# Three parts of queries and keys in HBM, and three repeating reads in place of one

**Profiler page.** The page is one execution under the profiler, slowest core; times in us unless marked ns, Lnnn a source line. Parts: engine busy times, 40 slices in busy tenths (PEclk is TensorE's granted clock), DMA queues, the critical chain, the costliest instruction groups (busy, mean ns, idle before and its releaser), DMA issues. The chain is left out here.

```text
span 237.7 us, 7497 instructions; the slowest of 8 cores (230.0 to 237.7 us)
## 1 busy us (share of the span) xinstructions
PE 218.8 (92%) x2828; PEld 176.6 (74%) x2828; DVE 159.5 (67%) x412; ACT 134.1 (56%) x300; POOL 60.7 (26%) x107
## 2 busy tenths in 40 slices
PE   6999499899999999999899997999999889989996
PEld 5787397797888857666587764776877677779995
DVE  4875536678979799799924496999549144256472
ACT  3499733444868652853888474969853606243300
POOL 5610225883602452520711840000000020000000
PEclk9999769999999999999999999999999999999999
DMA  5797911472769758777169358500160000000000
GB/s 88 173 199 118 391 47 30 107 169 65 182 160 275 166 168 183 146 232 211 34 187 239 93 176 209 172 3 0 30 243 3 0 3 0 3 0 3 0 0 15
DMA packets 24979, 26.86 MB, mean 113 GB/s; under 512 B 13248, under 2 KB 19136, under 8 KB 24320
## 3 DMA queue, kind: packets, MB, share of 16 engines
q1 hardware_dynamic: 24832, 26.25, 43.3%
q10 hardware_dynamic: 112, 0.13, 0.2%
HBM read 20.02 MB, written 6.36 MB: 111 GB/s over the span
## 5 line engine op out<-in xcount | busy, mean ns | idle before, releaser
L1283 ACT ACTIVATE pt<-bank 128x512 f32<-128x512 f32 x112 | 57.9, 617 | 6.0 <-PE bank L1016 5.8
L1508 DVE TENSOR_REDUCE nm<-bank 128x1 f32<-128x512 f32 x88 | 55.5, 682 | 2.5 <-PE bank L990 2.3
L1016 PE MATMUL bank<-qaf,kaf 112*128 112x128 bf16 x480 | 33.5, 219 | 1.0 <-issue 0.3
L1016 PEld LDWEIGHTS bank<-qaf,kaf 112*128 112x128 bf16 x480 | 28.6, 97 | 6.3 <-issue 2.8
L1034 PE MATMUL bank<-pt,vf 128*32 128x128 f32 x896 | 30.5, 276 | 0.3 <-ACT pt L1283 0.3
L990 PE MATMUL bank<-kaf,qaf 96*128 96x512 bf16 x88 | 24.8, 380 | 1.9 <-issue 1.4
L1034 PEld LDWEIGHTS bank<-pt,vf 128*32 128x32 f32 x896 | 22.7, 109 | 4.3 <-issue 1.2
L1675 POOL TENSOR_TENSOR rstd<-ve,neghalf 128x1 f32<-128x1 f32 x11 | 6.1, 552 | 67.8 <-DVE ve L1337 54.8
L890 PE MATMUL bank<-q_consts 128*128 128x128 f32 x136 | 21.8, 288 | 0.4 <-DMA q_consts<-in_q_consts 0.4
L1511 DVE TENSOR_REDUCE ft<-bank 128x4 f32<-128x512 f32 x32 | 20.2, 683 | 2.3 <-PE bank L996 2.2
L1536 DVE RECIPROCAL rec<-bank 128x8 f32<-128x8 f32 (+1 forms) x20 | 4.4, 220 | 24.2 <-PE bank L1041 23.7
(11 more groups left out here) (192 smaller groups left out, 409.4 us busy)
## 6 DMA issues: line engine op xcount, KB each, us to landing
kaf<-k_parts SPq DMA_DIRECT2D x5, 768.0 KB, 6.1
edge<-in_f_edges SPq DMA_DIRECT2D x6, 384.0 KB, 14.7
wg<-in_moe_gate SPq DMA_DIRECT2D x8, 256.0 KB, 5.1
wu<-in_moe_up SPq DMA_DIRECT2D x8, 256.0 KB, 5.7
edge<-in_moe_down SPq DMA_DIRECT2D x8, 256.0 KB, 4.6
qaf<-q_parts SPq DMA_DIRECT2D x10, 192.0 KB, 4.3
k_parts<-kp SPq DMA_DIRECT2D x5, 384.0 KB, 3.1
k_parts<-kp SPq DMA_DIRECT2D x5, 256.0 KB, 3.7
```

Source lines behind the costliest of these rows:

```text
L1016: last = pe.matmul(bank[:, P * r:P * r + P], kk[0:KROWS, h, P * kt:P * kt + P], q[0:KROWS, h, :], start=True, stop=True)
L1283: act.activation(pt(s_)[:, :, :], bank[:, :].rearrange("p (a t) -> p a t", a=4), ACT.Exp, scale=float(DH[kind]) ** -0.5).then_inc(sems['ex ...
L1508: dve.tensor_reduce(m[:, h:h + 1], bank[:], AX.X, ALU.max, negate=True).then_inc(sems[read(s_)], 1)
```

**Old kernel.**

- time before, median of 3: 238.2 us (237.28 to 240.57)
- the profiled execution: 239.43 us; span of its slowest core, core 0: 237.7 us
- spans of cores 0 to 7: 237.7, 230.0, 231.7, 234.9, 230.0, 232.5, 236.9, 231.9 us
- granted TensorE clock of cores 0 to 7: 0.986, 1.0, 1.0, 0.993, 1.0, 1.0, 0.993, 1.0
- core 0 busy: PE 218.8 us (92%), DVE 159.5, ACT 134.1, POOL 60.7
- core 0 DMA: 24979 packets, 13248 of them under 512 B; 26.86 MB; HBM read 20.02 MB, written 6.36 MB
- issue of q writes (three) and q read, median ns: 377, 377, 474; 326 (ten of each)
- issue of k writes (three) and k read, median ns: 372, 377, 489; 427 (seven of each)
- landing, us from issue: large k writes 4.3 (128 KB), 3.1 (384 KB), 3.7 (256 KB); large k reads 6.1 (768 KB); q writes 2.7, 2.1, 2.2; q reads 4.3 (192 KB)

**Reference program.**

```python
for c in range(6):
    q = ew[c, 0] * (nodes[c - 1] @ We[eq])
    k = ew[c, 1] * (nodes[snode] @ We[ek])
    v = ew[c, 2] * (nodes[in_v] @ We[ev])
    qh = (q @ Wq[c]).reshape(B, S, 8, 16)
    kh = (k @ Wk[c]).reshape(B, S, 8, 16)
    vh = (v @ Wv[c]).reshape(B, S, 8, 16)
    scores = einsum('bqhd,bkhd->bhqk', qh, kh) / 4
    o = einsum('bhqk,bkhd->bqhd', softmax(scores), vh) @ Wo[c]
    nodes[c] = act_w[c] * o + q
```

**Change tried.** The scratch tensors in HBM hold three blocks instead of six. A write is two DMAs instead of three: the high part once it is made, then the middle and low parts. A read is three DMAs instead of one. For queries each of the three reads one part and repeats it to the 48, 32 or 16 partitions that need it, by a source dimension of stride 0; for keys the three read the first three, two and one blocks. The counts of the semaphores follow.

```diff
-            own['SP'] = [('q_out%d' % q_slot(*s_[2:4]), 48) if k == 'qw' else ('q_in%d' % q_slot(*s_[2:4]), 16)]
+            own['SP'] = [('q_out%d' % q_slot(*s_[2:4]), 32) if k == 'qw' else ('q_in%d' % q_slot(*s_[2:4]), 48)]
...
-            own['SP'] = [(k_out(s_[1:]), 48) if k == 'kw' else (k_in(s_[1:]), 16)]
+            own['SP'] = [(k_out(s_[1:]), 32) if k == 'kw' else (k_in(s_[1:]), 48)]
...
-        qd = [nc.dram_tensor(f"q_parts{n}", (6, P, P), bf16, kind="Internal").ap() for n in range(NQF)]
-        kd = nc.dram_tensor("k_parts", (6, P, SQ), bf16, kind="Internal").ap()
+        qd = [nc.dram_tensor(f"q_parts{n}", (3, P, P), bf16, kind="Internal").ap() for n in range(NQF)]
+        kd = nc.dram_tensor("k_parts", (3, P, SQ), bf16, kind="Internal").ap()
...
                     W('q_hi_Pool', made)
-                    sp.dma_start(to[0:3].rearrange("b p t -> p b t"), QP[n][:, 0:1, :].broadcast_to([P, 3, P])).then_inc(sem_, 16)
+                    sp.dma_start(to[0], QP[n][:, 0, :]).then_inc(sem_, 16)
                     W('q_split_Pool', made)
-                    sp.dma_start(to[3:5].rearrange("b p t -> p b t"), QP[n][:, 1:2, :].broadcast_to([P, 2, P])).then_inc(sem_, 16)
-                    sp.dma_start(to[5], QP[n][:, 2, :]).then_inc(sem_, 16)
+                    sp.dma_start(to[1:3].rearrange("b p t -> p b t"), QP[n][:, 1:3, :]).then_inc(sem_, 16)
...
-                    sp.dma_start(qa(c, t)[0:96, :, :].rearrange("p h t -> p (h t)"), qd[slot].rearrange("b (d h) t -> (b d) (h t)", d=16)).then_inc(sems['q_in%d' % slot], 16)
+                    for part in range(3):
+                        lo, n = 16 * QPART.index(part), QPART.count(part)
+                        rows = qd[slot][part].rearrange("(d h) t -> d (h t)", d=16).unsqueeze(0).broadcast_to([n, 16, 8 * P])
+                        sp.dma_start(qa(c, t)[lo:lo + 16 * n, :, :].rearrange("p h t -> p (h t)"), rows).then_inc(sems['q_in%d' % slot], 16)
...
                     W('k_hi_Pool', made)
-                    sp.dma_start(kd[5, :, lo:lo + w], KP[:, 0, lo:lo + w]).then_inc(sem_, 16)
+                    sp.dma_start(kd[0, :, lo:lo + w], KP[:, 0, lo:lo + w]).then_inc(sem_, 16)
                     W('k_split_Pool', made)
-                    sp.dma_start(kd[0:3, :, lo:lo + w].rearrange("b p t -> p b t"), KP[:, :, lo:lo + w]).then_inc(sem_, 16)
-                    sp.dma_start(kd[3:5, :, lo:lo + w].rearrange("b p t -> p b t"), KP[:, 0:2, lo:lo + w]).then_inc(sem_, 16)
+                    sp.dma_start(kd[1:3, :, lo:lo + w].rearrange("b p t -> p b t"), KP[:, 1:3, lo:lo + w]).then_inc(sem_, 16)
...
-                    sp.dma_start(ka(c)[0:96, :, lo:lo + w], kd.rearrange("b (d h) t -> (b d) h t", d=16)[:, :, lo:lo + w]).then_inc(sems[k_in(s_[1:])], 16)
+                    rows = kd.rearrange("b (d h) t -> (b d) h t", d=16)
+                    for first, n in ((0, 3), (3, 2), (5, 1)):
+                        sp.dma_start(ka(c)[16 * first:16 * first + 16 * n, :, lo:lo + w], rows[0:16 * n, :, lo:lo + w]).then_inc(sems[k_in(s_[1:])], 16)
```

**Predicted.** TensorE (PE) was taken to bound the touched stretch. Added issues 1.5 us, late key read 0.4, lighter traffic -0.5 and clock fall 0.3 gave 1.7 over 238.2, less a little for another core ending last: 239.5 us, range 236.5 to 242.3.

**Effect.** Slower: a run takes 7.9% more time than it did.

The changed kernel takes 256.25 us (median of 4, 254.99 to 258.45) against 238.21 us before: a ratio of 1.079, 95% interval 1.073 to 1.085. It is slower by 18 us. In some executions the cores of one die run longer at a lower granted clock; the ratios and intervals here leave these out, the medians do not.

The account below looks back on a forecast made before the run.

Parts of the forecast that it names:

- small gaps, 0.58 and 1.63 us: Core 0's PE waits for reads: 0.58 us before the second tile's scores of node 0, 1.63 us at 147 us.
- The saving off the path: Halved writes remove about 3 MB, but mostly land while the queue waits for GpSimd or issues other steps.
- the 0.5 us credited for lighter traffic: Over the whole kernel, lighter traffic gives perhaps 0.5 us back.
- The price of the query read: Node 0's issue burst, 46.19 to 52.58 us: three more issues at about 0.5 us, read complete 1.5 us later.
- the gap of 0.58 us: PE's wait on core 0 before the second tile's scores of node 0; predicted to become about 2 us.
- 0.4 us for the last key read: Key read at 142.09 us, behind query writes: last part issued about 1 us later, some 0.4 us seen.
- The clock fall: Some chance of a lower granted clock after the longer gap, as on core 6; counted at 0.3 us.

**Why the prediction was wrong.**

The prediction was 239.5 us in a range of 236.5 to 242.3, no change of more than 2%, 79 in 100; measured were 256.25 us.

**Main cause.** The query reads with a repeating source ran on three and two of the 16 DMA engines instead of all. Their median time from first issue to landing rose from 4.3 to 7.1 us, so PE stood still for them and then worked at the lower clock: in the touched stretch 13.4 us more idle and 6.3 us more busy on core 0, for the same matmuls. With the query part alone put back the kernel took 241.6 us. The kernel before with its query read cut in three took 242.3 us with mergeable rows, but 256.5 us when the six stored blocks were merely spaced so that block and row could not merge, with nothing repeated. The pattern, not the repetition and not the number of reads, makes up most of the 18 us.

**What bounds the kernel, right, but read too lightly.** The prediction said that PE bounds the stretch and waits for reads only in small gaps, 0.58 and 1.63 us. The small gaps were taken for a sign that reads matter little. They were the end of chains with little slack. The read issued at 78.66 us before landed at 81.16, and PE took its rows up at 83.25: 2.1 us to spare. After the change the same read took 3.5 us longer to land and was issued 1.2 us later against PE's work, and PE stood still for 2.6 us. Another gap at the score loads of the later nodes was 3.1 us, where on core 0 none before 147 us had been above 0.5.

**The saving off the path, not separated.** Half of the written bytes went and no time came back from it that can be seen. No run changed the writes alone, so neither this nor the 0.5 us credited for lighter traffic is shown.

**The price of the query read, the step that failed.** The prediction counted three more issues up to the last part of the first query read, "at about 0.5 us an issue", so that the read is complete 1.5 us later and the gap of 0.58 us becomes about 2. In that count the queries cost nothing net: two query writes lose an issue each and one query read gains two, so the three come from the keys. The prediction took the landing after the last issue as unchanged and the issue of the new pattern as that of the old. But the issue of a repeating part took 628 ns in the median against 326, and after it the packets went through two or three engines. The count also stopped at the wrong read: the load behind the gap waited for the second of the two query reads, which has two issues more. The gap became 5.89 us, and the query part cost about 15 us of the 18. As a price of issues alone the estimate was of the right size: with the keys alone changed the gap was 1.94 us on core 0, and three plain query reads in place of one cost 3 us in all.

**The keys, about as priced.** The prediction had 0.4 us for the last key read, beside the three issues above. The whole key part costs about 2 us with the queries as before (241.6 us against 239.6, ratio interval 0.2 to 2.2%), which is near the 1.5 + 0.4 that its issues were priced at. Its reads have block and row as one dimension.

**The clock fall, mis-sized.** 0.3 us had been set down. PE's busy time in the touched stretch rose by 6.3 us on core 0, most visibly behind the gap of 5.89 us, where 4 us of work ran at 0.50. In the profiled executions the mean granted clock of the cores was 0.953 to 0.979 in the changed kernel and 0.986 to 1.0 with the query part put back. The Trainium skill, "TensorE: Matmul & The Clock Gate", section "What's actually happening", says that the engine has two clocks, 1.2 and 2.4 GHz, and nothing between. The granted 0.50 and 1.00 of the windows here agree; a value such as 0.82 is the mean of a window in which the clock changed.

**What could have been known.** The Trainium skill, "DMA: Bandwidth & Descriptors", section "Why a DMA increments its semaphore by 16 and not by 1", says that a DMA runs on the largest number of engines up to 16 that divides the slowest dimension (other than 1) of both source and destination. By that, the sources (3, 16, 2 KB), (2, 16, 2 KB) and (16, 2 KB), read to 48, 32 and 16 partitions, give 3, 2 and 16 engines, the one with six spaced blocks 6, and 96 merged rows 16. The traces agree in each case: shares of 0.14 to 0.18 and of 0.38 of the DMA engines, the read of one block on more than ten engines, and 23, 7 and 16 updates of the semaphore for a read.

**Open.** How the 14 us between merged and spaced blocks divide into fewer engines and longer issues was not separated by a run. The traces say that the issues are the small part: on core 0 the three issues of a read take 1.5 us with merged and 1.8 us with spaced blocks, while the landing comes 4.2 and 6.7 us after the first issue. And with each query read made by six plain reads of 16 rows out of three stored parts the queue issues for longer in all (29.6 us against 18.1), and the kernel took 248.1 us, 8 us less. How 2.5 us a read add up to 14 us was not worked out gap by gap.

**What to carry to other kernels.**

Before a DMA is rewritten, write down the outermost dimension of both its patterns after merging: here a stride of 0, or a gap between blocks, turned 48 rows into 3 blocks and 16 engines into 3, at the same bytes read. And find out which read the waiting load waits for: its start against the landing times tells it. If data must be repeated, store the copies adjacent and read them as one list of rows, unless the writes are shown to be on the path. Where one queue issues for many chains, count issues as well: going from one to three plain reads for each of ten query tiles cost 3 us in this kernel.

**What was not expected of the hardware.**

A pattern that does not merge costs the issuing queue more as well: 746 ns in the median for one read of 96 rows in six spaced blocks, 326 ns for the same rows merged; 628 ns for the repeating and the spaced reads alike, 420 ns for plain ones. It falls on parts of more than one block: the three parts of one repeating read, of three, two and one blocks, took 747, 620 and 406 ns. And a read that repeats the same rows is not slow by itself: six plain reads of 16 rows, which fetch the high part three times, left waits at the score loads of the later nodes of 2.8 us in all, where the changed kernel had 10.6 us.
